# One VectorE product per message tile with 22 outputs, gathers led by 8 tiles, biases copied into four PSUM banks

**Profiler page.** How to read it: one execution, slowest core, us unless ns; L and a number is a source line. 1 busy time by engine, 2 the same in 40 slices (tenths; PEclk the granted TensorE clock), 3 DMA queues, 4 the chain that set the end, 5 groups by cost and what they waited for, 6 DMA issues and landing times. The chain is left out here.

```text
span 39462.1 us, 467574 instructions
## 1 busy us (share of the span) xinstructions
PE 28438.5 (72%) x92254; PEld 16241.7 (41%) x92255; DVE 26451.1 (67%) x43514; ACT 12789.0 (32%) x39116; POOL 29080.5 (74%) x30158
## 2 busy tenths in 40 slices
PE   5333335544475332369999999999999999999999
PEld 5000013334375332344444445444444444444444
DVE  7443432222152111159998998999899989998998
ACT  0000001111120000025555555555555555555555
POOL 1776766656613656669997997899799979997997
PEclk8555556655565555579999999999999999999999
DMA  0220012210031000011111111111111111111111
GB/s 20 43 43 26 21 30 71 71 38 22 22 88 23 13 13 13 13 30 48 47 47 42 47 47 41 49 47 47 42 47 48 47 42 47 47 48 42 48 47 41
DMA packets 1452455, 1591.41 MB, mean 40 GB/s; under 512 B 953756, under 2 KB 1115535, under 8 KB 1346959
## 3 DMA queue, kind: packets, MB, share of 16 engines
q1 hardware_dynamic: 743720, 1056.16, 8.2%
q0 software_dynamic: 645120, 473.02, 6.0%
q10 hardware_dynamic: 63360, 59.50, 0.5%
HBM read 1342.34 MB, written 246.33 MB: 40 GB/s over the span
## 5 line engine op out<-in xcount | busy, mean ns | idle before, releaser
L2043 PE MATMUL l3m_p_w<-en,l3m_hid 128*128 128x512 f32 x39936 | 19721.1, 618 | 186.6 <-DMA l3m_hid<-hid_t 89.5
L2102 DVE TENSOR_REDUCE l3m_xg<-l3m_prod 128x32 f32<-128x1056 f32 x9984 | 12473.5, 1249 | 177.2 <-POOL l3m_prod L1937 0.8
L1930 POOL DMA_INDIRECT l3m_xg<-wide_table,l3m_mt x9984 | 9802.4, 982 | 2609.8 <-issue 1595.2
L1937 POOL TENSOR_TENSOR l3m_prod<-l3m_rest,l3m_xg 128x352 f32<-128x352 f32 x9984 | 9449.6, 947 | 279.4 <-ACT l3m_rest L1985 101.5
L2043 PEld LDWEIGHTS l3m_p_w<-en,l3m_hid 128*128 128x128 f32 x39936 | 6792.0, 190 | 5462.6 <-issue 4871.6
L1985 ACT COPY l3m_rest<-l3m_p_w 128x352 f32<-128x352 f32 x9984 | 4516.9, 452 | 9707.4 <-POOL l3m_prod L1937 4915.5
L2114 DVE TENSOR_TENSOR l3m_prod<-l3m_p_w,l3m_xg 128x512 f32<-128x512 f32 x9984 | 6790.4, 680 | 133.5 <-DMA l3m_xg<-wide_table,l3m_mt 110.7
L2059 PEld LDWEIGHTS l3m_p_sum<-room,l3m_apart 128*125 128x125 f32 x21120 | 3938.9, 197 | 5637.9 <-issue 5637.9
L1971 ACT ACTIVATE l3m_apart<-iota_lo,l3m_lo 128x125 f32<-128x125 f32 x10560 | 4180.1, 400 | 0.0
L2059 PE MATMUL l3m_p_sum<-room,l3m_apart 128*125 x21120 | 3326.2, 246 | 691.9 <-issue 619.9
L2118 DVE TENSOR_TENSOR l3m_prod<-l3m_p_w,l3m_xg 128x160 f32<-128x160 f32 x9984 | 3127.6, 313 | 0.0
(11 more groups left out here) (376 smaller groups left out, 21480.7 us busy)
## 6 DMA issues: line engine op xcount, KB each, us to landing
l3m_hid<-hid_t SPq DMA_DIRECT2D x624, 1024.0 KB
l3m_xg<-wide_table,l3m_mt POOLq DMA_INDIRECT x9984
hid_t<-l_hid SPq DMA_DIRECT2D x110, 1024.0 KB
order_src_bk<-dst_bucket SPq DMA_DIRECT2D x52, 808.0 KB
order_dst_bk<-src_bucket SPq DMA_DIRECT2D x52, 808.0 KB
l_rec<-by_dst SPq DMA_DIRECT2D x110, 272.0 KB
l_xg<-table,l_mt POOLq DMA_INDIRECT x1760
l1a_xg<-table,l1a_mt POOLq DMA_INDIRECT x1760
```

What stands on the lines that cost most here:

```text
L1930: pool.indirect_dma_start(xg[s][:, j, 0:2 * D], None, wide_table[:, :], bass.IndirectOffsetOnAxis(ap=mt[s][:, j, 0:1].bitcast(I32), axis=0 ...
L1937: pool.tensor_tensor(prod[j % RING][:, OWN:D, 0:D], o_i(rest[j % RING][:, :]), state_of(s, j, D - OWN), ALU.mult).then_inc(pooled, 1)
L2043: ins = pe.matmul(p_w[j % 2][:, c * 512:(c + 1) * 512], hid[s][:, j * P:(j + 1) * P], en2[:, c * 512:(c + 1) * 512], start=True, stop=True)
L2102: dve.tensor_reduce(xg[s][:, j, 2 * D:3 * D], prod[j % RING][:, :, :], AX, ALU.add).then_inc(msgs, 1)
```

**Timings so far.**

| what | before |
|---|---|
| median of 3 executions (lowest to highest) | 39476.33 us (39471.85 to 39484.49) |
| the profiled execution: its time, its span | 39463.89 us, 39462.1 us |
| busy: TensorE, VectorE, ScalarE, GpSimd | 28438.5, 26451.1, 12789.0, 29080.5 us |
| GpSimd's gathers of the messages, 9,984 | 9802.4 us, mean 982 ns |
| GpSimd's products, 9,984 of 128x352 | 9449.6 us, mean 947 ns |
| VectorE's reduces, 9,984 of 128x1056 | 12473.5 us, mean 1249 ns |
| VectorE's products, 9,984 each of 128x512 and 128x160 | 6790.4 and 3127.6 us, mean 680 and 313 ns |
| ScalarE's copies of the rest, 9,984 of 128x352 | 4516.9 us, mean 452 ns |
| ScalarE's first operation for the one-hot rows, 10,560 of 128x125 | 4180.1 us, mean 400 ns |
| TensorE from the first matmul of a tile to that of the next, where it had fallen behind | 1.94 us (27011.12 to 27013.06) |

**Computes.**

```python
out = relu(n_feat @ lin0_w.T + lin0_b)
h = out
eh = relu(e_feat @ en1_w.T + en1_b)                       # (E, 128)
w_e = (eh @ en2_w.T + en2_b).reshape(-1, D, D)            # a 32x32 matrix for each edge
for _ in range(STEPS):                                    # 6
    msg = einsum('ei,eio->eo', out[src], w_e)
    m = relu(segment_sum(msg, dst, num_segments=n_nodes) + conv_bias)
    gi = m @ wih.T + bih
    gh = h @ whh.T + bhh
    ir, iz, inn = split(gi, 3, axis=-1)
    hr, hz, hn = split(gh, 3, axis=-1)
    r, z = sigmoid(ir + hr), sigmoid(iz + hz)
    n = tanh(inn + r * hn)
    h = out = (1 - z) * n + z * h
```

**Patch.** In the messages, VectorE multiplies 22 outputs in one instruction (OWN from 21 to 22), which waits for ScalarE's copy alone; ScalarE's copy and GpSimd's product have 10 outputs. Gathers are issued 8 tiles ahead (before: 20), and the rows of a group are waited for in four quarters with a semaphore of their own each (before: one for the group). The fetch of the indices comes later in SyncE's order. In the tail the one-hot rows are made by VectorE, in one comparison a tile, and not by ScalarE in two operations. In the update, the gate biases are spread once to 125 partitions (new phase l3b) and ScalarE copies them into one of four PSUM banks ahead of each round, in place of a matmul on top of a bank of two; the last matmul of a round writes 384 columns, not 512, and TensorE waits for the copied biases and no longer for VectorE. PLACE is the number of drains in a setup phase, here one less.

```diff
@@ -1777,6 +1777,21 @@
+        gates = sb("gates", [LO, 4 * P])
+        with Phase("l3b") as ph:
+            p_b = ph.ps("p_b", [P, 4 * P])
+            spread = ph.sem("spread")
+            with nc.Block() as block:
+                @block.tensor
+                def _(pe):
+                    pe.matmul(p_b[0:LO, :], ones[0:2, 0:LO], gbias[:, :], start=True, stop=True).then_inc(spread, 1)
+                @block.vector
+                def _(dve):
+                    dve.wait_ge(spread, 1)
+                    dve.tensor_copy(gates[:, :], p_b[0:LO, :])
+            ph.end()
         class StateProducts:
@@ -1848,7 +1863,7 @@
                 HD = D * D
-                OWN = 21
+                OWN = 22
                 REST = HD - OWN * D
@@ -1864,14 +1879,14 @@
                 hid_in = [ph.sem(f"hid_in{s}") for s in range(2)]
-                rows_in = [ph.sem(f"rows_in{s}") for s in range(2)]
-                distances, hits, mats, used, copied, pooled, msgs, joined, biased, summed, added, cleared, begun = (ph.sem(n) for n in (
+                rows_in = [[ph.sem(f"rows_in{s}{q}") for q in range(4)] for s in range(2)]
+                distances, hits, mats, used, copied, pooled, msgs, joined, biased, summed, added, cleared, begun, found = (ph.sem(n) for n in (
                     "distances", "hits", "mats", "used", "copied", "pooled", "msgs", "joined", "biased",
-                    "summed", "added", "cleared", "begun"))
+                    "summed", "added", "cleared", "begun", "found"))
...
-                EARLY = 4
+                LEAD = 8
                 PARTS = 4
@@ -1887,7 +1902,7 @@
                             if not first:
-                                sp.wait_ge(joined, g * PARTS + 1)
+                                sp.wait_ge(joined, g * PARTS + 3)
                                 sp.sem_inc(begun, 1)
@@ -1909,9 +1924,9 @@
                                 g = i * 2 + s
-                                fetch(g, s)
                                 fetch_lo(i * 2 + (s - 1), 1 - s)
                                 fetch_hid(g, s)
+                                fetch(g, s)
                         fetch_lo(TG - 1, 1)
@@ -1929,35 +1944,33 @@
                                 xg[s][:, j, 0:2 * D], None, wide_table[:, :],
-                                bass.IndirectOffsetOnAxis(ap=mt[s][:, j, 0:1].bitcast(I32), axis=0)).then_inc(rows_in[s], 16)
+                                bass.IndirectOffsetOnAxis(ap=mt[s][:, j, 0:1].bitcast(I32), axis=0)).then_inc(rows_in[s][j // (G // PARTS)], 16)
...
                             t = (i * 2 + s) * G + j
+                            if j % (G // PARTS) == 0:
+                                pool.wait_ge(rows_in[s][j // (G // PARTS)], i * (16 * G // PARTS) + 16 * G // PARTS)
                             pool.wait_ge(copied, t + 1)
...
-                        def group(i, s, left=2):
-                            pool.wait_ge(rows_in[s], i * (16 * G) + 16 * G)
+                        def group(i, s, last=False):
                             for j in range(G):
                                 times(i, s, j)
-                                if j + EARLY < G:
-                                    if left >= 1:
-                                        gather(i + s, 1 - s, j + EARLY)
-                                elif left >= 2:
-                                    gather(i + 1, s, j + EARLY - G)
+                                if j + LEAD < G:
+                                    gather(i, s, j + LEAD)
+                                elif not last:
+                                    gather(i + s, 1 - s, j + LEAD - G)
                         pool.sem_inc(pooled, POOLED)
-                        for j in range(G):
+                        for j in range(LEAD):
                             gather(0, 0, j)
-                        for j in range(EARLY):
-                            gather(0, 1, j)
                         with pool.Fori(0, TG // 2 - 1) as i:
...
                             group(i, 1)
-                        group(TG // 2 - 1, 0, left=1)
-                        group(TG // 2 - 1, 1, left=0)
+                        group(TG // 2 - 1, 0)
+                        group(TG // 2 - 1, 1, last=True)
@@ -1990,8 +2003,8 @@
                             t = (i * 2 + s) * G + j
-                            if j == 0:
-                                act.wait_ge(rows_in[s], i * (16 * G) + 16 * G)
+                            if j % (G // PARTS) == 0:
+                                act.wait_ge(rows_in[s][j // (G // PARTS)], i * (16 * G // PARTS) + 16 * G // PARTS)
                             act.copy(prod[j % RING][:, :, D:D + 1], xg[s][:, j, D:2 * D, None]).then_inc(biased, 1)
@@ -2030,8 +2043,6 @@
                                 clear(i * 2 + s, s)
-                                for j in range(G):
-                                    distance(i, s, j)
@@ -2049,7 +2060,7 @@
                                 pe.load(row_regs, window_d[0:1, bass.ds(g * G, G)])
-                                pe.wait_ge(hits, g * 4 + 4)
+                                pe.wait_ge(found if tail else hits, g * 4 + 4)
@@ -2094,9 +2105,20 @@
-                        def reduce(g, s, j):
+                        def find(i, s):
+                            g = i * 2 + s
+                            dve.wait_ge(lo_in[s], i * 16 + 16)
+                            for j in range(G):
+                                if j % 4 == 0:
+                                    dve.wait_ge(summed, g * G + (j + 4))
+                                ins = dve.tensor_scalar(apart[s][:, j, :], iota_lo[:, :], lo[s][:, j:j + 1], None, ALU.is_equal)
+                                if j % 4 == 3:
+                                    ins.then_inc(found, 1)
+                        def reduce(g, s, j, last=False):
                             t = g * G + j
-                            dve.wait_ge(used, t + (USED + 1))
+                            if last:
+                                dve.wait_ge(used, t + (USED + 1))
                             dve.wait_ge(pooled, t + (POOLED + 1))
@@ -2106,17 +2128,12 @@
                                 dve.load([add_regs[0]], off_d[0:1, bass.ds((g - 2) * G, 1)])
-                            dve.wait_ge(rows_in[s], i * (16 * G) + 16 * G)
                             for j in range(G):
-                                dve.wait_ge(mats, g * G + (j + 1 + MATS))
-                                dve.wait_ge(msgs, g * G + (j + 1))
-                                dve.tensor_tensor(prod[j % RING][:, 0:D // 2, 0:D], o_i(p_w[j % 2][:, 0:512]),
-                                                  state_of(s, j, D // 2), ALU.mult)
+                                if j % (G // PARTS) == 0:
+                                    dve.wait_ge(rows_in[s][j // (G // PARTS)], i * (16 * G // PARTS) + 16 * G // PARTS)
                                 dve.wait_ge(copied, g * G + (j + 1))
-                                dve.tensor_tensor(prod[j % RING][:, D // 2:OWN, 0:D], o_i(p_w[j % 2][:, 512:OWN * D]),
-                                                  state_of(s, j, OWN - D // 2), ALU.mult).then_inc(used, 1)
+                                dve.tensor_tensor(prod[j % RING][:, 0:OWN, 0:D], o_i(p_w[j % 2][:, 0:OWN * D]),
+                                                  state_of(s, j, OWN), ALU.mult).then_inc(used, 1)
                                 if adds and j == 10:
@@ -2124,38 +2141,43 @@
-                        dve.memset(acc_room[:, :], 0.0)
-                        dve.drain().then_inc(used, USED)
+                        dve.sem_inc(used, USED)
+                        dve.sem_inc(found, TG * 4)
                         dve.sem_inc(msgs, MSGS)
                         dve.sem_inc(added, ADDED)
+                        dve.memset(acc_room[:, :], 0.0)
                         group(0, 0, first=True, adds=False)
...
                         for j in range(G - LATE, G):
-                            reduce(TG - 1, 1, j)
-                        with dve.Fori(TG // 2 - 1, PG // 2) as i:
+                            reduce(TG - 1, 1, j, last=True)
+                        with dve.Fori(TG // 2 - 1, PG // 2 - 1) as i:
                             for s in range(2):
+                                find(i + 1, s)
                                 dve.load([add_regs[0]], off_d[0:1, bass.ds((i * 2 + s) * G, 1)])
                                 add(i * 2 + s, s)
+                        for s in range(2):
+                            dve.load([add_regs[0]], off_d[0:1, (PG - 2 + s) * G:(PG - 2 + s) * G + 1])
+                            add(PG - 2 + s, s)
                 ph.end()
             with Phase("l3g") as ph:
+                p_g = [ph.ps(f"p_g{s}", [P, 512]) for s in range(4)]
                 products = StateProducts(ph)
...
                 p_t = [ph.ps(f"p_t{s}", [P, 512]) for s in range(2)]
-                p_g = [ph.ps(f"p_g{s}", [P, 512]) for s in range(2)]
```

(25 more changed lines are left out.)

**After the run.**

| what | before | after |
|---|---|---|
| median of 8 executions (lowest to highest) | 39470.29 us (39449.97 to 39484.49) | 38617.27 us (38604.09 to 38635.77) |
| the profiled execution's span | 39462.1 us | 38617.4 us |

The account below looks back on a forecast made before the run. GpSimd's product was taken to set the message tile's period, 2.10 us falling to 2.03; 750 us there, 210 in the tail, 100 in the update and 50 at step starts made about 1,100 us saved: 38,380 us, range 38,100 to 38,850.

Parts of the forecast that it names:

- the main term: Messages, 9,984 tiles: GpSimd's shorter product saves 0.075 us per tile, 750 us in all.
- all four terms: Messages 750 us, tail 210, update 100, start of each step 50; together about 1,100 us saved.
- The main cause: Steady messages: GpSimd, without slack, sets 2.10 us a tile; its product falls 0.94 to 0.86 us, the period to 2.03.
- That VectorE could take the output on because two products became one: Messages: VectorE, about 0.1 us to spare, does one product of 704 elements in 0.89 us.
- TensorE needed 1.94 us while it caught up, so it follows: Messages: TensorE's 1.94 us a tile lets it keep up with the new period of 2.03 us.
- VectorE stays below 2.0 us: Messages: with its merged product at 0.89 us, VectorE's time a tile stays below 2.0 us.
- The tail: Tail: VectorE waits 262 us over five steps for sums; its single comparison saves some 35 us a step, 210 in all.
- The update: Update: the 1.12 us bias matmul leaves each of 150 rounds, idle ScalarE takes the copies; 100 us saved.
- The start of a step: Each step's start: first product waits for four gathers instead of 18 us for sixteen; 50 us saved.
- The way to a slower kernel: Messages: gathers held up behind the 1 MB hidden-row load stall 624 groups 3 us each, 1,870 us; 40,250 us; slower 0.05.

**Why the prediction was right, and where it was off.**

It forecast 38,380 us, in 38,100 to 38,850; 38,617 us was measured, 853 us saved of 1,100 forecast. The direction and the mechanism of the main term held; the sizes of all four terms were off, two too large and two too small. Messages and tail together brought 373 us less than forecast, the update and the start of a step some 100 us more: the total came nearer than its parts did, and that much is luck.

**The main cause, that GpSimd set the pace of a tile and got a shorter product: right, and shown.** The forecast read GpSimd as the engine without slack and VectorE with some 0.1 us to spare. The change takes GpSimd's product from 352 to 320 elements, 947 to 877 ns, and its pace from 2.105 to 2.035 us a tile; the messages gave 538 of the 853 us. With all of the change but this, 21 outputs on VectorE and 11 on GpSimd, the messages took 2.104 us a tile, what they took before, and the kernel kept only 307 us, nearly all from outside them. The forecast of 0.86 us for the shorter product went by proportion; there is a fixed part, and 0.877 was measured. The Trainium skill's page "GPSIMD Engine Reference" (section 3.1, "Elementwise — side-by-side cycle accounting") gives about 2.6 cycles an element for an elementwise operation on two tensors, which at the page's 1.2 GHz is an estimate of 2.17 ns; the traces agree, (947 - 877) / 32 = 2.19 ns.

**That VectorE could take the output on because two products became one: right, as the second part of the gain.** With the output moved in the kernel before and nothing else, VectorE set the pace at 2.070 us a tile, GpSimd waited 445 us for copies, and the messages gave 339 of the 538 us. The merged product without the moved output gave nothing there (2.104 us a tile). With the change and its product cut in two again the messages took 2.106 us: cut, it costs VectorE 0.06 us a tile, and the change's product waits for ScalarE's copy where the first half waited for the matmul alone, which the rows make the likely cause of the 0.036 us between that run and the 2.070; not shown, since the gathers' lead and waits differ as well. So the moved output needed room on VectorE, and the merged product made it, for more than its later start cost.

**"TensorE needed 1.94 us while it caught up, so it follows": the step that failed.** The forecast took 750 us, 0.075 a tile, from GpSimd's pace alone; 538 came, 0.054 a tile. TensorE's pace between groups was read and its pause once a group was not: its sequencer loads 32 register values in two loads of 1.10 us each, back to back, and the array is idle for about 1 us of that, once in a group of 16 tiles. Before the change VectorE lost nothing by it, since it waited for GpSimd anyway. After it VectorE is the slower by its own account: 16 tiles at 1.957 us, 0.60 for the group's add, 0.87 lost in the pause, together 32.8 us a group against GpSimd's 32.56. With the two loads cut into four halves at four tiles, each under its matmuls, the messages took 2.033 us a tile, 179 us less in all, TensorE's idle time before the sums fell from 645.1 to 24.7 us and VectorE's before its product from 539.5 to 38.5 us. So the forecast of 2.03 was right as GpSimd's floor, and the pause kept the kernel off it. The other 33 of the missing 212 us are of the size that GpSimd's product leaves open: it fell by 0.070 us where 0.075 a tile were taken. "VectorE stays below 2.0 us" held in steady stretches and not over a group, with the add and the pause.

**The tail, 210 us forecast: 49 came.** The reading was that ScalarE's two operations for the one-hot rows were what the sums waited for, and of VectorE's wait in the tail, 262 us in five steps or 52 a step, some 35 us a step were to go. The sums did wait for these rows, but not for long: TensorE's 16 sums of a group take 6.9 us in the trace of before, of 8.2 us a group, and TensorE is idle for the 1.2 to 1.6 us between:

```profile
28215.55 6.92 PE L2059 MATMUL l3m_p_sum<-room,l3m_apart 128*125 x32 [1.55 <-ACT l3m_apart L1976]
```

VectorE now makes the rows sooner, and the tail runs at TensorE's sums, 47.24 us for seven groups (the last of the messages and six more, 6.75 each) without a gap:

```profile
27819.52 47.24 PE L2070 MATMUL l3m_p_sum<-room,l3m_apart 128*125 x224 [4.12 <-ACT room L2014]
```

A wait row names what came last, and says nothing of how far behind it the next limit lies.

**The update, 100 us forecast: 158 came.** The forecast took the bias matmul, 1.12 us of TensorE, out of each of 150 rounds and counted about 0.67 us a round for it. The transposes show 78.4 us for 24 rounds before and 51.9 after, 1.1 us less a round. That is about the bias matmul's price, though the last matmul of a round got shorter besides, 1.02 to 0.81 us; ScalarE's copies (0.59 us) added nothing that shows. Of these parts none was run alone, and the same update took 75.6 us in the run that only moved the output in the kernel before, so up to 17 of the 158 us may be no more than the spread between executions.

**The start of a step, 50 us forecast: 81 came in five steps**, 43.2 to 27.2 us between the last transpose and the next first product, and most of 16 us more before the first product of all (21.1 to 8.5 us from the first gather to it). The forecast was that the first product, which had waited 18 us for sixteen gathers, would wait for four. Its wait fell to 4.0 us, and the first gather came 2.5 us sooner. It is not the four gathers that end that wait: ScalarE's first copy, which the one product needs from its start, ended 0.1 us before the product in each step.

**The way to a slower kernel, that late gathers stall a group at a lead of 8 tiles: did not happen.** In the whole profile after the change gathers are named as the wait of VectorE's product three times, with 4.0 us each, at the start of a step, and never inside one.

**What to carry to other kernels.**

Where two engines run within a few per cent of each other, write down the pace of each alone, over a whole group with its once-a-group work, before moving work between them: here an output moved off GpSimd, or an instruction saved on VectorE, gave all, some or nothing by what the other engine allowed. An idle gap that costs nothing while another engine is slower comes due when that engine gets faster; look for gaps of the feeding engine that recur with the loop, its sequencer's loads among them, and spread them under running work. For a stretch where one engine waits for another, price the next limit too: the tail's saving was cut to a quarter by sums that had been right behind the wait.

**What the runs showed of the hardware.**

- A load of 16 registers took TensorE's sequencer 1.10 us, one of 8 registers 0.59 us: about 64 ns a register and little fixed. Two of them in a row outlast the 1.98 us of matmuls issued ahead of them, and the array then stands for about 1 us. The Trainium skill's page "Runtime: NRT & Kernel Launch" (section "Instruction fetch mechanics") gives about 200 ns a register for register loads, which the page describes as loads from HBM; these runs show a third of that, for values in SBUF.
- VectorE's product out of PSUM took 680 ns for 512 elements, 850 for 672 and 883 for 704, in the pages' means: about 1.06 ns an element, and about 0.14 us for each instruction on its own. Back to back some 0.08 us of that overlaps: 2.02 us a tile with products of 512 and 192 elements, 1.957 with one of 704.
